# A low part moved to VectorE and nine dummy products added in a gated cross-attention layer with experts

**Trace summary.** One profiled execution on the slowest core, in us unless ns is written; L12 is line 12 of the kernel. 1 busy time (PEld: TensorE's weight loads), 2 busy tenths in 40 slices (PEclk: granted clock), 3 DMA queues, 4 the chain that ended last, 5 costly groups with the idle time before them and its releaser, 6 DMA issues. The chain is left out here.

```text
span 225.9 us, 3440 instructions; the slowest of 8 cores (223.9 to 225.9 us)
## 1 busy us (share of the span) xinstructions
PE 216.9 (96%) x1202; PEld 150.4 (67%) x1202; DVE 110.4 (49%) x205; ACT 114.9 (51%) x200; POOL 141.3 (63%) x134
## 2 busy tenths in 40 slices
PE   7979999999999999999998999999999999999993
PEld 3346643454563553887786888888888888888882
DVE  3677655685777613542963665124224314304404
ACT  4987887985799993536532433333333333333000
POOL 5488757885769997406568398665665665566110
PEclk9985799999999999999999999999999999999999
DMA  6456483434438006999990000000000000000004
GB/s 120 125 182 177 93 252 64 107 75 108 107 99 259 34 3 154 249 268 344 286 266 19 1 3 0 0 0 0 3 0 0 0 3 0 0 0 1 3 0 186
DMA packets 15577, 20.28 MB, mean 90 GB/s; under 512 B 2684, under 2 KB 8856, under 8 KB 15560
## 3 DMA queue, kind: packets, MB, share of 16 engines
q1 hardware_dynamic: 15560, 20.06, 32.1%
HBM read 13.68 MB, written 1.05 MB: 65 GB/s over the span
## 5 line engine op out<-in xcount | busy, mean ns | idle before, releaser
L710 DVE TENSOR_REDUCE negmax<-ps_s 128x1 fp32r<-128x512 f32 x64 | 42.1, 686 | 19.0 <-PE ps_s L881 18.7
L514 POOL TENSOR_TENSOR arena<-probs,arena 128x512 fp32r<-128x512 f32 x30 | 39.2, 1311 | 15.2 <-ACT arena L638 15.2
L638 ACT ACTIVATE arena<-probs 128x512 fp32r<-128x512 f32 x30 | 18.9, 632 | 54.5 <-PE ps_t L823 19.8
L600 ACT ACTIVATE probs<-ps_t 128x512 f32<-128x512 f32 x64 | 36.4, 596 | 11.0 <-PE ps_t L902 10.4
L519 POOL TENSOR_TENSOR arena<-hv,arena 128x512 fp32r<-128x512 f32 x16 | 21.0, 1311 | 25.6 <-DVE arena L808 25.6
L881 PE MATMUL ps_s<-arena 96*128 96x512 f32 x64 | 32.9, 515 | 1.1 <-DVE negmax L710 0.7
L902 PE MATMUL ps_t<-arena 97*128 97x512 f32 x64 | 28.8, 453 | 1.4 <-ACT arena L592 0.9
L492 POOL TENSOR_TENSOR sdn_raw<-probs 128x512 f32<-128x512 f32 x16 | 20.4, 1278 | 7.4 <-ACT probs L600 5.2
L881 PEld LDWEIGHTS ps_s<-arena 96*128 96x128 f32 x64 | 13.4, 209 | 16.6 <-DVE negmax L710 10.7
L821 PE MATMUL ps_t<-xt,arena 128*128 128x512 f32 (+1 forms) x64 | 23.6, 368 | 0.5 <-ACT hv L657 0.5
L821 PE MATMUL ps_s<-xt,arena 128*128 128x512 f32 (+1 forms) x64 | 23.4, 365 | 0.1
(11 more groups left out here) (165 smaller groups left out, 405.7 us busy)
## 6 DMA issues: line engine op xcount, KB each, us to landing
arena<-arena SPq DMA_DIRECT2D x81, 64.0 KB, 2.0
probs<-in_L_ffn_Wgate SPq DMA_DIRECT2D x5, 512.0 KB, 10.2
probs<-in_L_ffn_Wup SPq DMA_DIRECT2D x5, 512.0 KB, 11.2
probs<-in_L_ffn_Wdown SPq DMA_DIRECT2D x5, 512.0 KB, 11.3
xa<-in_x SPq DMA_DIRECT2D x4, 256.0 KB, 4.3
ct<-in_ctx SPq DMA_DIRECT2D x4, 256.0 KB, 4.5
sup_raw<-in_L_ffn_Ws_up SPq DMA_DIRECT2D x1, 1024.0 KB, 6.8
sdn_raw<-in_L_ffn_Ws_down SPq DMA_DIRECT2D x1, 1024.0 KB, 10.9
```

The source lines that it names most:

```text
L514: gp.tensor_tensor(shaped(w_slot(u)[:, 1, :], src), src, shaped(w_slot(u)[:, 0, :], src).bitcast(F32), ALU.subtract).then_inc(wlo_rdy, 1)
L600: nc.scalar.activation(probs[:, g % 2, h % HG, c, :], ps_t[c % 2][:], ACT.Exp).then_inc(t_free, 1)
L638: nc.scalar.activation(shaped(w_slot(u)[:, 0, :], src), src, ACT.Copy).then_inc(whi_rdy, 1)
L710: v.tensor_reduce(negmax[:, h % 2, c:c + 1], ps_s[c % 2][:], axis=AX.X, op=ALU.max, negate=True)\
```

**Starting point.**

| what | before |
|---|---|
| median of 3 runs | 228.38 us (228.34 to 230.12) |
| the profiled execution's own time | 227.77 us |
| its span on the slowest core, core 1 | 225.9 us |
| spans of cores 0 to 7 | 225.8, 225.9, 225.7, 223.9, 225.6, 225.3, 224.7, 225.5 us |
| mean granted TensorE clock of cores 0 to 7 | 0.985, 0.977, 0.985, 0.985, 0.977, 0.983, 0.983, 0.984 |
| busy: TensorE, VectorE, ScalarE, GpSimd | 216.9, 110.4, 114.9, 141.3 us |

**Reference program.**

```python
# x, ctx: (16, 256, 512) float32; 8 heads a batch
x = x + tanh(g_xattn) * xattn(layernorm(x), ctx, ctx)
x = x + tanh(g_ffn) * ffn(layernorm(x))

def xattn(q, k, v):            # a head: 32 rows of the sequence; attention runs over the 512 columns
    qh, kh, vh = (t.reshape(b * 8, 32, 512) for t in (q, k, v))
    sm = softmax(einsum('bdm,bdn->bmn', qh, kh) / sqrt(32))
    return einsum('bmn,bcn->bcm', sm, vh).reshape(b, 256, 512)

def ffn(x):                    # 6 of 8 routed experts by a top-k gate, and a shared one
    h = silu(einsum('td,ndh->tnh', x, Wgate) + bgate) * (einsum('td,ndh->tnh', x, Wup) + bup)
    eo = einsum('tnh,nhd->tnd', h, Wdown) + bdown
    return einsum('tnd,tn->td', eo, w) + silu(x @ Ws_up + bs_up) @ Ws_down + bs_down
```

**Patch.** The low part of Q for head 1 is computed on VectorE, not on GpSimd, with the counts of the semaphores adapted. The list of dummy products is sorted, loses the positions beyond the last slot, which gave no product, and gains 2, 4, 4, 4 and 5; four more stand ahead of the first transposed product. The 1 MB load of the shared expert's up weights is issued ahead of the stacking of head 6, not of head 7.

```diff
--- before.py
+++ after.py
@@ -69,11 +69,12 @@
 DERIVE = 90
 SPLITS = (56, 56, 57, 58, 79, 82)
 UP_FILL = (91, 93, 84, 88)
+TURN_FILLS = 4
 WARM = 22
-FILLS = (20, 38, 0, 30, 7, 13, 1, 53, 16, 4, 57, 2, 121, 66, 104, 175, 135, 218, 203, 241, 179, 276)
+FILLS = (0, 1, 2, 2, 4, 4, 4, 4, 5, 7, 13, 16, 20, 30, 38, 53, 57, 66)
 ROWS_AT = (4, 4)
 SMALL_LD = 8
-SUP_LD = 7
+SUP_LD = 6
 EXP_LD = 16
 
 
@@ -125,6 +126,8 @@
         if n < len(slots):
             slots[n].insert(0, ("fill",))
     seq = [x for s in slots for x in s]
+    at = seq.index(("probT", 0, 0))
+    seq[at:at] = [("fill",)] * TURN_FILLS
 
     ffn = []
     middle = {0: ["route1"], 1: ["route2"]}
@@ -293,7 +296,7 @@
         wb_full, wb_rdy = sem("wb_full"), sem("wb_rdy")
         o_full, o_rdy, stored = sem("o_full"), sem("o_rdy"), sem("stored")
         N_SMALL = 10
-        N_ENGINE = [6] + [2] * (HG - 1)
+        N_ENGINE = [6, 3, 2, 2]
         N_DMA = [0] + [3] * (HG - 1)
 
         def exp_raw(e):
@@ -473,14 +476,14 @@
                         pool.wait_ge(qh_rdy, g + 1)
                         gp.tensor_tensor(to[:, QL, :], normed(g)[:], to[:, QH, :].bitcast(F32), ALU.subtract).then_inc(q_rdy, 1)
                         before = (q_rdy, g)
-                elif kind == "stack" and piece[1] > 0:
+                elif kind == "stack" and piece[1] > 1:
                     j = piece[1]
                     rows = slice(HR * j, HR * j + HR)
                     pool.wait_ge(*before)
                     pool.wait_ge(qh_rdy, 1)
                     gp.tensor_tensor(qst[0][HR:2 * HR, j, :], qn[rows, :], prep[0][rows, QH, :].bitcast(F32), ALU.subtract)\
                         .then_inc(low_rdy, 1)
-                    pool.wait_ge(low_rdy, j)
+                    pool.wait_ge(low_rdy, j - 1)
                 elif kind == "presum":
 
                     h, c = piece[1:]
@@ -564,7 +567,8 @@
                     else:
                         if g == 2:
                             act.wait_ge(stk0[0], N_ENGINE[0])
-                            act.wait_ge(low_rdy, HG - 1)
+                            act.wait_ge(stk0[1], N_ENGINE[1])
+                            act.wait_ge(low_rdy, HG - 2)
                         elif g == 3:
                             act.wait_ge(q_rdy, 2)
                         act.wait_ge(ln1_nb, g)
@@ -702,6 +706,10 @@
                     dve.wait_ge(stk0[0], N_ENGINE[0] - 2)
                     v.tensor_tensor(qst[0][HR:2 * HR, 0, :], qn[0:HR, :], qst[0][0:HR, 0, :].bitcast(F32), ALU.subtract)\
                         .then_inc(stk0[0], 1)
+                elif kind == "stack" and piece[1] == 1:
+                    dve.wait_ge(qh_rdy, 1)
+                    v.tensor_tensor(qst[0][HR:2 * HR, 1, :], qn[HR:2 * HR, :], prep[0][HR:2 * HR, QH, :].bitcast(F32),
+                                    ALU.subtract).then_inc(stk0[1], 1)
                 elif kind == "score":
                     h, c = piece[1:]
                     dve.wait_ge(s_full, h * NC + c + 1)
@@ -873,7 +881,7 @@
                     g, j = h // HG, h % HG
                     if g == 0 and c == 0:
                         pe.wait_ge(stk0[j], N_ENGINE[j])
-                        wait(pe, low_rdy, j)
+                        wait(pe, low_rdy, j - 1)
                         wait(pe, stk_dma[j], 16 * N_DMA[j])
                     elif c == 0:
                         pe.wait_ge(stk[h], 96)
```

**Predicted.** The prediction took VectorE's maxima, ScalarE's evictions, then TensorE's clock to pace the first heads, with ScalarE binding next. A 1.8 us gain less 0.4 us for VectorE's product gave -1.4 us: 227.0 us, range 225.5 to 228.8.

**Effect.** Change in run time: +0.72%.

The changed kernel takes 231.41 us in the median of 20 runs (228.93 to 233.06), beside 228.75 us for the kernel before in 20 runs (228.00 to 230.51). The ratio of the two is 1.0072, with a 95% interval of 1.0041 to 1.0103. That ratio leaves out the runs that lie over 1.5% above the fastest of their kernel, here six of the changed kernel, whose slowest cores took 230.6 to 231.3 us; the quotient of the plain medians is 231.41 / 228.75 = 1.0116. The profiled execution took 232.25 us.

What follows compares the result with a forecast made beforehand.

Steps and rivals of the forecast that it cites:

- the two waits: In the first heads, TensorE's waits: 0.66 us for VectorE before head 1's scores, 0.89 us for ScalarE before the first transposed product.
- give 1.8 us: From 13.67 to 25.38 us, with the clock up, ScalarE binds at 93% busy; the stretch needs 9.9 us, gaining 1.8 us.
- 0.4 us shows: In the first heads, VectorE's added product brings head 1 up to 0.68 us later; partly hidden, so charged 0.4 us.
- The sum: Over the kernel, a gain of 1.8 us less a charge of 0.4 us, or -1.4 us.
- ScalarE's wait for GpSimd's small operation: In the first heads, ScalarE's chain awaits this operation 0.49 us, which was to hide part of VectorE's added 0.68 us.
- the gain should last: After the first heads, the later engines follow the heads in order, so the gain was to stay; no loss charged.
- at worst the clock falls: Strongest slower way, in the first heads: clock falls anyway, VectorE's 0.68 us stays on the path, 229.1 us; slower had chance 0.10.
- part of the gain may be hidden: At the kernel's end, cores at mean clock 0.985 finish within 0.1 to 0.2 us of the longest, possibly hiding some gain.

**Why the prediction was wrong.**

The forecast was 227.0 us, 1.4 us less than before, in a range of 225.5 to 228.8 us. The kernel came out slower, at 231.41 us beside 228.75 us.

The main cause is an edit that the prediction didn't count: the 1 MB load of the shared up weights, issued one head earlier. It stands in the one DMA queue that also brings the stacked operands of each head (its stack), and the stack right behind it comes late: the 64 KB pieces issued from 23.0 to 28.5 us took 6.0 us to land on the slowest core, beside 2.0 us on the same core before. On the slowest core of the changed kernel, TensorE waits 2.54 us for the stack of head 6, the clock behind that wait is 0.62 from 34 to 42 us, and the core ends at 230.5 us beside 224.8 us on an undisturbed one. With that edit alone the kernel before took 231.70 us beside 228.12 us, a ratio of 1.0158; with it alone taken out of the change, 228.61 us, a ratio of 1.0020. When the load was moved to head 11, the wait moved with it to head 11. As the slowest of eight cores counts, one late stack on one core is enough. The Trainium skill, "DMA: Bandwidth & Descriptors", section "Two DMAs through the same engine are not ordered", says that the descriptors of one queue of a DMA engine start in order; the trace agrees, with the wait found at the head behind the load in each of its three places.

Point by point:

- *That dummy products in the two waits keep the clock up and give 1.8 us.* Right in mechanism for the dummy products alone, near in size. With them alone the clock from 13.67 to 25.38 us is 1.00 on seven cores and 0.85 on one, beside 0.56 to 0.74 before, and ScalarE's busy time there, on the core that was slowest before, 11.10 us beside 9.20 us. From the first score of head 0 to that of head 6 the median core takes 1.3 us less (21.6 beside 22.9 us). They cost nothing: the first transposed product starts at 14.9 to 15.9 us, as before.
- *That VectorE's product, the low part of Q for head 1, costs 0.68 us, of which 0.4 us shows.* Mis-sized, and a wait left out. The product took 1.12 to 1.24 us on the five cores where GpSimd's product of the same shape ran beside it, and 0.68 us on the other three. From the first score to the first transposed product the cores had taken 6.8 to 7.0 us; they took 7.7 us where it didn't overlap and 8.2 to 10.3 us where it did, the longest (9.2 to 10.3 us) on the three cores whose clock fell all the same. What the sum left out is the wait that it opens: it stands between two of VectorE's maxima, and TensorE now waits 0.93 to 1.49 us for the second one, ahead of the last score of head 0, where no dummy product stands and no kernel with this product on GpSimd waits. From the first score of head 0 to that of head 6, with the load at its old place, the product cost the median core 1.9 us, more than the 1.3 us that the dummy products gave; about half of that stands at full clock (22.4 to 22.8 us beside 21.3 to 21.6 us), the rest on the five cores whose clock fell. ScalarE's wait for GpSimd's small operation hid nothing: that operation needs VectorE's statistics, and the wait grew from 0.49 to 1.72 us. The Trainium skill, "GPSIMD Engine Reference", section "1. Specifications", says that GpSimd shares its SBUF interfaces with VectorE and contends with VectorE's instructions that have two SBUF inputs. The trace agrees: 1.24 us beside 0.68 us. The product was moved to an engine that was not free of the one it came from.
- *That the gain should last, as the later engines follow the heads in order.* This step failed even without the earlier load. The stacks come by DMA in their own time. With the dummy products alone two cores waited 1.43 and 2.33 us for the stack of head 7, and the kernel took 229.85 us beside 228.12 us, a ratio of 1.0076, while two cores that met no wait ended at 224.1 and 223.8 us. With the dummy products and the earlier load, but no product on VectorE, six cores waited for the stack of head 6, up to 4.26 us, and the ratio was 1.0163, beside one core and 1.0072 for the whole change. VectorE's product, which holds the heads back, hid part of what the earlier load costs.
- *That at worst the clock falls and VectorE's product stays on the path, 229.1 us.* The clock did fall, to 0.82 to 0.94 from 13.67 to 25.38 us on three cores of the changed kernel. With the load put back it fell on five, and the kernel took 228.61 us beside 228.12 us, 0.5 us more where 0.7 us had been allowed. The stronger way to the slower side was a wait for a DMA, and neither the path nor its time was named.
- *That cores at a mean clock of 0.985 end within 0.1 to 0.2 us of the slowest, so that part of the gain may be hidden.* This holds for cores 0 and 2 of the kernel before, but core 3, at the same mean clock, ended 2.0 us earlier, at 223.9 us.

What stays open: whether any place of the load lets the 1.3 us through. Only places ahead of heads 6, 7 and 11 were tried. With the load ahead of head 11, four cores waited 0.52 to 1.27 us for the stack of head 8, ahead of which ten small loads stand in the queue; these were never moved. Nor was it tried whether a stack is late because it stands behind the load in its queue, or because both share the DMA engines; the load issued from another engine's queue would be a test.

**What to carry to other kernels.**

Read every line of a diff, and for a transfer that moves ask what stands behind it in its queue and how much time that one has to spare: 1 MB ahead of a stack with no time to spare cost 1.6% in the kernel before. Where stages are fed just in time, a faster stage only finds the next feed unready, so look for the margin of each feed before a gain upstream is counted to the end. An operation moved from GpSimd to VectorE is priced with GpSimd's work that runs at the same moment, not by its time when GpSimd is idle, and with the wait that it opens at its new place: dummy products at the old waits don't fill that one.

**What was not expected of the hardware.**

- A VectorE product with 32 rows of 512 float32 elements was stretched from 0.68 to 1.24 us by 0.69 us of overlap with a GpSimd product, whose own time hardly changed (1.26 beside 1.27 us). With the load put back, two cores had less overlap: 0.21 us of it gave 0.77 us, and 0.40 us gave 0.95 us.
- The same wait of 1.49 us for VectorE left the clock at 1.00 on core 0 of the changed kernel and was followed on core 6 by 0.63 from 10 to 14 us and 0.52 from 14 to 18 us. Cores that run one program can differ in that, so a wait has to be judged on all of them.
- The 1 MB load landed 6.2 to 8.3 us after its issue in the changed kernel: 6.2 to 6.6 us on the odd cores and 7.6 to 8.3 us on the even ones. With the load's edit alone it was 6.0 to 6.9 us on the odd cores and 8.0 to 8.4 us on the even ones, and only even cores waited for the stack of head 6. It is no fixed order: in the kernel before it was 6.2 us on core 6, 8.2 us on core 5 and 8.4 us on core 7. Why the cores differ was not tried.
